# Reordering the two ends of both attentions in a fused two-layer kernel

**Trace summary.** One profiled execution on the slowest core, in us unless ns is written; L12 is line 12 of the kernel. 1 busy time (PEld: TensorE's weight loads), 2 busy tenths in 40 slices (PEclk: granted clock), 3 DMA queues, 4 the chain that ended last, 5 costly groups with the idle time before them and its releaser, 6 DMA issues. The chain is left out here.

```text
span 1063.1 us, 20817 instructions
## 1 busy us (share of the span) xinstructions
PE 935.2 (88%) x6663; PEld 729.2 (69%) x6670; DVE 766.9 (72%) x1443; ACT 562.2 (53%) x1087; POOL 350.7 (33%) x485
## 2 busy tenths in 40 slices
PE   1789999999798889999659999999999999985775
PEld 1555555555687778999448888888888888863554
DVE  5778888883476443565467888888888888765985
ACT  1067888876343322665244455555555555534774
POOL 4002222112107500000434444555555554323771
PEclk9989999998799899999879999999999999998999
DMA  3444554543125320553110000000000010000001
GB/s 107 133 137 161 159 163 153 154 136 93 51 75 166 112 80 21 160 179 123 47 60 16 11 26 25 25 25 25 25 25 25 25 30 1 1 1 1 21 25 35
DMA packets 63212, 75.32 MB, mean 71 GB/s; under 512 B 11155, under 2 KB 52068, under 8 KB 63140
## 3 DMA queue, kind: packets, MB, share of 16 engines
q1 hardware_dynamic: 60068, 66.00, 19.9%
q0 software_dynamic: 3072, 8.39, 2.5%
HBM read 40.35 MB, written 21.10 MB: 58 GB/s over the span
## 5 line engine op out<-in xcount | busy, mean ns | idle before, releaser
L519 ACT ACTIVATE a_probs<-a_p 128x512 f32<-128x512 f32 x256 | 140.1, 595 | 57.6 <-PE a_p L311 55.5
L398 DVE TENSOR_REDUCE a_mx<-a_p 128x4 f32<-128x1024 f32 x128 | 153.4, 1220 | 15.5 <-PE a_p L289 15.5
L311 PE MATMUL a_p<-a_stack 32*128 32x256 f32 x512 | 93.0, 333 | 16.5 <-ACT a_probs L519 12.4
L311 PEld LDWEIGHTS a_p<-a_stack 32*128 32x128 f32 x512 | 60.9, 187 | 63.6 <-ACT a_probs L519 43.8
L1772 ACT ACTIVATE c_sq<-c_pj 128x512 f32<-128x512 f32 x78 | 46.5, 596 | 84.8 <-PE c_pj L1413 83.9
L1487 PE MATMUL c_out<-c_late_hi,c_o_hi 128*128 128x256 f32 x256 | 87.1, 340 | 1.7 <-DVE c_o_lo L1644 1.7
L1925 POOL DMA_INDIRECT c_gathered<-results_dram,index x32 | 35.4, 1107 | 153.5 <-DVE c_wqk L1725 146.0
L1899 POOL TENSOR_TENSOR c_rms<-c_ms,c_half_neg 128x4 f32<-128x4 f32 x80 | 81.3, 1016 | 12.2 <-POOL c_ms L1896 0.6
L1904 POOL TENSOR_TENSOR c_probs<-c_probs,c_inv 128x512 f32<-128x512 f32 x64 | 66.3, 1036 | 45.6 <-DVE c_inv L1639 45.6
L1606 DVE TENSOR_REDUCE c_ssq<-c_sq 128x4 f32<-128x512 f32 x80 | 54.4, 680 | 28.4 <-ACT c_sq L1772 28.4
L289 PE MATMUL a_p<-a_stack 31*128 31x256 f32 x512 | 68.0, 349 | 7.3 <-DVE a_mx L398 4.5
(11 more groups left out here) (353 smaller groups left out, 2681.7 us busy)
## 6 DMA issues: line engine op xcount, KB each, us to landing
a_stack<-a_split SPq DMA_DIRECT2D x48, 256.0 KB
stage<-in_mix_w_dram SPq DMA_DIRECT2D x19, 384.0 KB, 3.3
stage<-in_att_w_dram SPq DMA_DIRECT2D x10, 512.0 KB, 3.7
rows_dram<-a_zeros SPq DMA_DIRECT2D x13, 384.0 KB, 3.7
two_xn<-rows_dram SPq DMA_DIRECT2D x39, 128.0 KB, 2.8
results_dram<-kept_row_y SPq DMA_DIRECT2D x39, 128.0 KB, 1.7
a_bit_f<-in_bit_w_dram SPq DMA_DIRECT2D x12, 256.0 KB, 3.1
c_bits<-in_bit_w_dram SPq DMA_DIRECT2D x12, 256.0 KB, 2.8
```

Source lines behind the costliest of these rows:

```text
L311: last = nc.tensor.matmul(p2[k % 2][:, c * D:(c + 1) * D], stacks[n % SLOTS][rows, g, 1, c * P:(c + 1) * P], stacks[n % SLOTS][rows, g, 0, ...
L398: nc.vector.tensor_reduce(out, p1[pair][:].rearrange("p (i c s) -> p i c s", i=2, c=2), AX.X, ALU.max, negate=True).then_inc(s["max_done"], 1)
L519: nc.scalar.activation(probs[g % 2][:, j, :, :].rearrange("p c t -> p (c t)"), p2[k % 2][:], ACT.Exp).then_inc(s["exp_done"], 1)
```

**Timings so far.**

| what | value |
|---|---|
| median of 3 runs (lowest to highest) | 1065.65 us (1060.42 to 1068.56) |
| the profiled execution's own time | 1064.69 us |
| span of its profile | 1063.1 us |
| TensorE busy | 935.2 us (88%) |
| VectorE busy | 766.9 us (72%) |
| ScalarE busy | 562.2 us (53%) |
| GpSimd busy | 350.7 us (33%) |
| granted TensorE clock, mean | 0.958 |

**Reference program.**

```python
def _L1_xattn_ref(hidden_states, encoder_hidden_states, Wq, Wk, Wv, Wo, q_norm_w, k_norm_w):
    q = (hidden_states @ Wq).reshape(B, S, N_HEADS, HEAD_DIM)
    k = (encoder_hidden_states @ Wk).reshape(B, S_enc, N_KV_HEADS, HEAD_DIM)
    v = (encoder_hidden_states @ Wv).reshape(B, S_enc, N_KV_HEADS, HEAD_DIM)
    q = rms_norm(q, q_norm_w)
    k = rms_norm(k, k_norm_w)
    ...
    scores = jnp.einsum('bqhd,bkhd->bhqk', q, k) * scale
    probs = jax.nn.softmax(scores, axis=-1)
    out = jnp.einsum('bhqk,bkhd->bqhd', probs, v)
    out = out.reshape(B, S, N_HEADS * HEAD_DIM)
    return out @ Wo
```

**Patch.** Instructions keep their operations; their order changes, with four exceptions: attention1's first batch gets a PSUM bank for each of its six projections, its last batch gets four banks for scores, an exponential of one column whose result is unused is added (it loads the table), and one wait of ScalarE is gone. In attention0 two loads move up and GpSimd's root and clears change places. In mixture two pairs of operations change places. In attention1 three weight splits move to the stage's start and one behind the values; the first batch's order is rewritten on every engine, and the last batch has an order of its own in place of `step`.

```diff
# attention0, SyncE
+            load_x(1)
+            load_ctx(1)
             wait(sp, s["pool_set"], 3)
             sp.dma_start(neg_dram, mask_neg[:]...
...
-                if -2 <= b < 1:
+                if -1 <= b < 1:
                     load_x(b + 3)
                     load_ctx(b + 3)
# attention0, ScalarE
-            act.wait_ge(s["pool_set"], 13)
# attention0, GpSimd
             nc.gpsimd.memset(half_neg[:], -0.5).then_inc(s["pool_set"], 1)
+            pool.wait_ge(s["pool_set"], 1)
+            deviation(0)
             pool.wait_ge(s["weights_in"], 64)
             settle()
             for i, big in enumerate((NEG_HI, NEG_LO)):
                 nc.gpsimd.tensor_scalar(mask_neg[:, i, :], ...
-            pool.wait_ge(s["pool_set"], 1)
-            deviation(0)
+            pool.wait_ge(s["xn_done"], 2)
             for n in range(2, SLOTS):
                 nc.gpsimd.memset(stacks[n][:, :, 0, :].bitcast(F32), 1.0)...
# mixture, TensorE
             logits(1)
+            logits(2)
             turn(3)
-            logits(2)
# mixture, VectorE: split_weights(0) goes behind last_of["factor"]
# attention1, banks
+    def sc_of(b, i):
+        return (sc + pj)[i] if b.is_number(B - 1) else sc[i % 2]
+    def pt_of(b, i):
+        return tr[1 - i % 2] if b.is_number(B - 1) else tr[0 if i else 1]
     def pj_of(a, c):
-        return sc[c - 4] if a.is_number(0) and c >= 4 else pj[c % 2]
+        return (pv, out, pj[0], pj[1], sc[0], sc[1])[c] if a.is_number(0) else pj[c % 2]
# attention1, TensorE, first batch
             project(first, 0)
             project(first, 1)
-            transpose_k(first, False)
             wait(pe, s["xn_done"], 1)
             turn_first(xn, 0, tr[1]).then_inc(s["x_tr"], 1)
-            for c in range(2, 6):
-                project(first, c)
-            for i in range(2):
-                transpose_q(first, i)
+            project(first, 2)
+            project(first, 3)
+            transpose_k(first, False)
+            project(first, 4)
+            project(first, 5)
+            transpose_q(first, 0)
             transpose_in(fixed(1))
-            for i in range(2, 4):
+            for i in range(1, 4):
                 transpose_q(first, i)
# attention1, TensorE, last batch
-            step(fixed(B - 1), do_a=False, do_x=False)
-            project_out(fixed(B - 1), 3)
+            b = fixed(B - 1)
+            score(b, 0)
+            score(b, 1)
+            project_out(b.plus(-1), 3)
+            score(b, 2)
+            score(b, 3)
+            transpose_p(b, 0, False)
+            weigh(b, 0)
+            for i in range(1, HPK):
+                transpose_p(b, i, False)
+                project_out(b, i - 1)
+                weigh(b, i)
+            project_out(b, HPK - 1)
# attention1, VectorE, first batch: its order after
+            split_weights(EARLY, PIECES - 1)
+            combine(first)
+            normalise(first)
             sum_squares(first, 0)
             wait(dve, s["x_hi"], 1)
             split_first(0, tr[1]).then_inc(s["x_lo"], 1)
             combine(fixed(1))
+            scale(first, 0)
+            normalise(fixed(1))
             sum_squares(first, 1)
+            split_weights(PIECES - 1, PIECES)
+            dve.wait_ge(s["eps_done"], 4)
+            evacuate_k(first)
+            sum_squares(first, 2)
             scale(first, 1)
+            sum_squares(first, 3)
             scale(first, 2)
+            sum_squares(first, 4)
             scale(first, 3)
+            split_in(fixed(1))
+            scale(first, 4)
             combine(fixed(2))
-            split_weights(EARLY, PIECES)
# attention1, VectorE, last batch: shift 0, 1, total 0, shift 2, total 1, add_out(14),
# shift 3, total 2, split_out 0, total 3, split_out 1, row_statistics(14), split_out 2, 3
# attention1, ScalarE, first batch
+            split_weights(EARLY, PIECES - 1)
             square(first, 0)
             values(first)
+            nc.scalar.activation(unused[:], half_neg[:, 0:1], ACT.Exp)
+            split_weights(PIECES - 1, PIECES)
             wait(act, s["x_tr"], 1)
             copy(in_hi[:, 0:2, :]...
-            for k in range(1, 3):
+            for k in range(1, 4):
                 square(first, k)
             evacuate_q(first, 0)
-            square(first, 3)
+            square(first, 4)
             evacuate_q(first, 1)
-            square(first, 4)
+            evacuate_q(first, 2)
             split_in(fixed(1))
-            evacuate_q(first, 2)
             evacuate_q(first, 3)
-            split_weights(EARLY, PIECES)
# attention1, ScalarE, last batch: exp 0, 1, 2, evacuate_p 0, split_out 0, exp 3,
# then evacuate_p i, split_out i for i = 1, 2, 3
# attention1, GpSimd
             gather(0)
             gather(1)
-            root(fixed(0), 0)
             deviation(0)
             gather(2)
-            root(fixed(0), 1)
-            root(fixed(0), 2)
+            root(fixed(0), 0)
             deviation(1)
-            root(fixed(0), 3)
-            root(fixed(0), 4)
+            for k in range(1, 5):
+                root(fixed(0), k)
             gather(3)
```

More of the change, by code:

```diff
@@ L1078, in _ @@
             split_low(1)
-            split_weights(0)
             dve.wait_ge(last_of["total_in_sem"], 16 * (B // 2))
@@ L1084, in _ @@
                                            ALU.mult, ALU.mult).then_inc(s["last_chain"], 1)
+            split_weights(0)
             split_low(2)
@@ L1314, in attention1 @@
     o_lo = [sb(f"o_lo{i}", [P, 512], F32R) for i in range(2)]
+    unused = sb("unused", [P, 1])
     bits = [sb(f"bits{i}", [P, BIT_COLS]) for i in range(2)]
@@ L1397, in project @@
                 bank = pj_of(a, c)
-                if first and c >= 4:
+                if first:
                     pass
@@ L1453, in transpose_p @@
                 for h in range(HPK):
-                    last = nc.tensor.transpose(tr[0 if i else 1][:, h * P:(h + 1) * P],
+                    last = nc.tensor.transpose(pt_of(b, i)[:, h * P:(h + 1) * P],
                                                probs[i][:, h * P:(h + 1) * P], ident[:])
@@ L1461, in score @@
                 wait(pe, s["qt_read"], 4 * b.number + i + 1)
-                wait(pe, s["sub_done"], 4 * b.number + i - 1)
+                wait(pe, s["sub_done"], 4 * b.number + (min(i, 1) if b.is_number(B - 1) else i) - 1)
                 for h in range(HPK):
-                    last = nc.tensor.matmul(sc[i % 2][:, h * P:(h + 1) * P], q_t[b.parity][:, i, h * P:(h + 1) * P],
+                    last = nc.tensor.matmul(sc_of(b, i)[:, h * P:(h + 1) * P], q_t[b.parity][:, i, h * P:(h + 1) * P],
                                             k_t[b.parity][:, i, :], start=True, stop=True)
@@ L1628, in shift @@
                 wait(dve, s["sc_ready"], 4 * b.number + i + 1)
-                nc.vector.tensor_reduce(top[:, 4 * i:4 * i + 4], heads(sc[i % 2][:]), AX.X, ALU.max).then_inc(s["max_done"], 1)
+                nc.vector.tensor_reduce(top[:, 4 * i:4 * i + 4], heads(sc_of(b, i)[:]), AX.X, ALU.max).then_inc(s["max_done"], 1)
                 wait(dve, s["max_done"], 4 * b.number + i + 1)
                 wait(dve, s["pt_tr"], 4 * (b.number - 1) + i + 1)
-                nc.vector.tensor_tensor(heads(probs[i][:]), heads(sc[i % 2][:]), spread(top[:, 4 * i:4 * i + 4]),
+                nc.vector.tensor_tensor(heads(probs[i][:]), heads(sc_of(b, i)[:]), spread(top[:, 4 * i:4 * i + 4]),
                                         ALU.subtract).then_inc(s["sub_done"], 1)
@@ L1735, in _ @@
             combine(fixed(1))
+            scale(first, 0)
+            normalise(fixed(1))
             sum_squares(first, 1)
+            split_weights(PIECES - 1, PIECES)
+            dve.wait_ge(s["eps_done"], 4)
+            evacuate_k(first)
+            sum_squares(first, 2)
             scale(first, 1)
-            sum_squares(first, 2)
+            sum_squares(first, 3)
             scale(first, 2)
-            normalise(fixed(1))
-            sum_squares(first, 3)
+            sum_squares(first, 4)
             scale(first, 3)
+            split_in(fixed(1))
+            scale(first, 4)
             combine(fixed(2))
-            sum_squares(first, 4)
-            scale(first, 4)
-            split_in(fixed(1))
-            split_weights(EARLY, PIECES)
             step(fixed(0), before=False, bit=False)
@@ L1753, in _ @@
             step(fixed(B - 2), do_x=False, bit=False)
-            step(fixed(B - 1), do_a=False, do_x=False, bit=False)
-            add_out(fixed(B - 1))
-            row_statistics(fixed(B - 1))
+            b = fixed(B - 1)
+            shift(b, 0)
+            shift(b, 1)
+            total(b, 0)
+            shift(b, 2)
+            total(b, 1)
+            add_out(b.plus(-1))
+            shift(b, 3)
+            total(b, 2)
+            split_out(b, 0)
+            total(b, 3)
+            split_out(b, 1)
+            row_statistics(b.plus(-1))
+            split_out(b, 2)
```

(17 more changed lines are left out.)

**Effect.** Change in run time: -1.5%.

| | before | after |
|---|---|---|
| median | 1066.34 us (4 runs) | 1047.73 us (4 runs, 1046.46 to 1049.91) |
| ratio after to before | | 0.9845, 95% interval 0.9807 to 0.9882 |
| the profiled execution's own time | 1064.69 us | 1046.46 us |
| span of its profile | 1063.1 us | 1044.8 us |
| TensorE busy | 935.2 us (88%) | 930.4 us (89%) |

What follows compares the result with a forecast made beforehand. Chains of waits between engines, not one engine's throughput, were taken to bound the kernel where the change acts. Terms 5.5 + 0.5 + 10.5 + 2.5 = 19 us, so 1065.65 - 19 = 1046.7 us, range 1038 to 1056 us.

Steps and rivals of the forecast that it cites:

- chains of waits bound both ends: Where the change acts, waits between engines bind, not one engine's throughput; gains there should pass through the long steady loops unchanged.
- the start of attention1: Start of the second attention: 4 us from banks and squares plus 6.5 us from TensorE's wait, sum 10.5 us.
- the splits of weights moved out of the first step: Second attention's start: last weight pieces' splits and table load move into the wait for the gather, 6.5 us gained.
- The load of the exponential's table: Second attention's start: with the last weight splits it keeps TensorE waiting 7.37 us; moved into the wait for the gather.
- the stand: TensorE's idle wait of 7.37 us before 550.30 in the second attention's start; 6.5 us of it to be gained.
- A bank for each projection, and squares ahead of copies: Second attention's start, first transposed queries to first scores: 10.96 us, expected 4 us less.
- The start of attention0: First attention's start: normalisations freed of GpSimd's clears, root ahead of the mask; TensorE starts near 10.4, not 16.00, saving 5.5 us.
- the mixture: Mixture stage: one turn and one split change places, 0.5 us gained.
- the last batch: End of the second attention: the last batch runs alone; scores in their own banks come sooner, 2.5 us less.
- the scores come sooner in their own banks: End of second attention: reason given for 2.5 us less, though each group still passes weighing, two copies and output projection in series.
- The two rows that the forecast read: End of second attention, kernel before: second weighing waits for VectorE until 951.80; last sum is taken at 965.80.
- The strongest way to the other side: Three early splits delay the first combination, early row loads delay the mask rows, loops swallow the rest: about 1069 us.

**Why the prediction was right.**

The prediction was 1046.7 us, 19 us less than before, and 1047.73 was measured (1047.33 in a second series). Its view, that chains of waits bound both ends and that what is saved there passes through the steady loops, held: behind the first step, from its second pieces of projections to the last batch's last queries, the kernels with the late splits took 389.3 to 390.3 us and those with the early ones 388.0 to 388.3.

- The main cause of the outcome is the start of attention1. From the first gather to the last batch's last queries three profiles with the old start took 430.9 to 431.8 us and four with the new start 420.9 to 422.8, so 9.6 us; put alone into the kernel before it made it 8.3 us faster (1064.39 to 1056.08). The forecast was 10.5.
- Inside it, 6.5 us were forecast for the splits of weights moved out of the first step, and they are 5.4 net. From first scores to the next projections 13.4 us became 7.1. With the splits alone put back, TensorE stood 6.88 us again and ran the six matmuls behind at 1.2 GHz, 2.72 us in place of 1.50, which the forecast had not counted. Against that stands a cost it had not counted in this term: the splits, and the load of the last weight piece that they let start, run beside the gather in what had looked like an idle wait, one gather instruction takes 1.94 us in place of 0.96, and the first combination comes 1.8 us later. The load of the exponential's table, which the forecast counted among the causes of the stand, made at most 0.5 us of it: 7.37 to 7.39 us with the late load and 6.88 with the early one.
- A bank for each projection, and squares ahead of copies, were forecast at 4 us; with only the splits put back the stretch from gather to last queries took 427.2 us in one profile, so what is left of the gain is 431.4 - 427.2 = 4.2, give or take the 1.9 us by which equal starts lie apart.
- The start of attention0 was forecast at 5.5 us from the clears moved behind the first normalisations, and was 5.9: with the clears alone moved, the two normalisations took 0.74 us in place of 6.06 and the first matmul started at 10.88 in place of 16.00, 5.1 us; the root ahead of the mask gave the other 0.8. By the Trainium skill (SBUF — State Buffer, "Who interferes with whom") VectorE in a two-port mode and GpSimd exclude each other on a shared pair of ports; the traces agree in so far as the normalisation was done only when six clears were over, more than the one instruction that was running when it was dispatched (below).
- For the mixture, where one turn and one split change places, 0.5 us were forecast. VectorE's wait for the last router products is 3.68 us in every kernel with the new order, in place of 4.22 or 4.23, so 0.54 less; that it reaches the kernel's time is not shown, since the rest of attention0 and mixture took 488.4 to 492.8 us in one order and 487.7 to 489.7 in the other.
- The term that was mis-sized is the last batch: 2.5 us were forecast for its own order and banks. With the old order put back alone the stretch took 24.6 us against 24.2, so the order is worth 0.4; the 2.0 us between the two first profiles are mostly a clock of 0.93 in the kernel before. The step that did not hold is "the scores come sooner in their own banks", taken for a gain. The forecast gave its own reason for doubt, that each group still passes weighing, two copies and projection in series, and that held: from the first weighing to the fourth the old order took 13.2 us at full clock and the new one 12.2, and the first weighing itself came 0.5 us later behind the scores of all four groups. The two rows that the forecast read, the second weighing and the last sum, are 14.0 us apart in the kernel before; 12.4 at full clock in the same order (934.03 to 946.45), so 1.6 us of them were the clock's and not the order's.
- The strongest way to the other side, 1069 us, had three parts: the early splits hold up the first combination, the early row loads hold up the mask rows, and the loops swallow the rest. The first was real but small, 1.8 us. The row loads did not hold up the mask rows: the first products of the stacks start at 19.05 in place of 24.92, the same 5.9 us earlier as the first matmul. The loops swallowed nothing: with the start of attention1 alone in the kernel before, the stretch through them, from the first gather to the last queries, took 421.0 us, as in the changed kernel (420.9 and 422.8).

The terms as measured, 5.9 + 0.5 + 9.6 + 0.4 = 16.4 us, meet the ratio's 16.5, whose interval is 12.6 to 20.6; the medians' 18.6 and 17.1 lie in it too. The forecast's 19 was 2.6 us over the terms: 2.1 too much for the last batch and 0.9 for the start of attention1, 0.4 too little for attention0. With the measured terms the sum would have been 1049.3 us, so that 1046.7 came about 1 us from the measured 1047.73 is luck; that the size of the gain and its largest term were right is not.

**What to carry to other kernels.**

Look at both ends of a software pipeline by themselves: the first and last item have no neighbour to hide behind, and here the waits taken from the two starts (5.9 and 9.6 us) went straight into the time. At the end, where the steps of each group follow one another in series, earlier scores gave only 0.4 us. Work that must be done sometime belongs in a wait that another chain ends, but look for what that chain itself is doing meanwhile: moved work can lengthen the wait it was put into. And before a few microseconds between two profiles are put down to an order, compare the granted clock of that stretch, or take a second profile of the same code; a stretch that no one changed, 97 to 102 us here, says how large chance is.

**What the runs showed of the hardware.**

- One VectorE normalisation of 128x256, float32 from SBUF to SBUF, took 5.56 us beside a run of GpSimd clears and 0.37 us (half of the 0.74 for two) without them. It was dispatched at 10.30, 0.17 us after the first of six GpSimd clears in a row (four of 0.95 us and two that took 1.95 us together), and ended at 15.86, 0.2 us after the sixth; whether it stood through them or advanced slowly, the trace does not say. GpSimd's small operation on 16 partitions beside the same normalisations did little (1.00 us for the two against 0.74).
- The second gather instruction of GpSimd took 1.94 or 1.95 us in each of four profiles in which VectorE subtracted 128x1024 float32 tiles beside it, both inputs in SBUF, and 0.96 in the four without; the first one, beside the start of the same subtractions, kept its 0.98. The Trainium skill (SBUF — State Buffer, "Who interferes with whom") infers that such a subtraction does not hold up the making of descriptors, though by the same section one with two SBUF inputs contends with a GpSimd instruction that reads SBUF. The measurement speaks for a hold-up of 1 us; but a 512 KB load issued within 0.1 us of that instruction's start stands in the same four profiles and not in the others, and no run parts the two. The gather's rows came 1.8 us later.
- With the same instructions and the same busy times of the other engines, the last stage took 97.2 to 97.5 us in five of the eight profiles, 98.6 in one, and 99.9 and 101.6 in two with a granted clock of 0.87 in place of 0.92.
